# A two-layer image network: ScalarE's copy of B and VectorE's softplus add take other places in the state-space part

## What was changed

On ScalarE the copy of B for the seventh group (`b_psum(c, 6)`) is called before the second half's softplus steps instead of between their exponentials and logarithms. On VectorE the softplus add (`front_delta`) is called between the two scan pairs of the seventh group instead of ahead of that group's scans.

```diff
@@ -2473,9 +2473,9 @@
                 b_psum(c, 5)
                 decay_psum(c, q, 5)
                 decay(c, q, 6)
+                b_psum(c, 6)
                 front_abs(f, qf, 1)
                 front_exp(f, qf)
-                b_psum(c, 6)
                 front_log(f, qf)
                 decay_psum(c, q, 6)
                 decay(c, q, 7)
@@ -2511,8 +2511,10 @@
                     dve.wait_ge(s_du.sem, s_du.at(c, h + 1))
                 nc.vector.tensor_tensor(t0[:, :, :], t0[:, :, :], du[:, q, h, :].unsqueeze(1).broadcast_to([P, 2, CH]), ALU.mult).then_inc(s_m.sem, 1)
 
-            def scan(c, k, fresh):
+            def scan(c, k, fresh, between=None):
                 if c is None:
+                    if between:
+                        between()
                     return
                 g, h = gh(k)
                 dve.wait_ge(s_m.sem, s_m.at(c, k + 1))
@@ -2593,8 +2597,7 @@
                 scan(c, 5, s.fresh_core)
                 times_du(c, q, 6)
                 carry_out(c, 5)
-                front_delta(f, qf)
-                scan(c, 6, s.fresh_core)
+                scan(c, 6, s.fresh_core, lambda: front_delta(f, qf))
                 times_du(c, q, 7)
                 carry_out(c, 6)
                 scan(c, 7, s.fresh_core)
```

## What the kernel has to compute

```python
u = x.transpose(0, 2, 3, 1).reshape(b, h * w, c)          # x: normalized output of layer 0
xs, z = jnp.split(u @ W_in, 2, axis=-1)
xc = silu(causal_depthwise_conv4(xs) + conv_b)
dt, Bm, Cm = jnp.split(xc @ W_xproj, [DT_RANK, DT_RANK + D_STATE], axis=-1)
delta = jax.nn.softplus(dt @ W_dt + b_dt)
A = -jnp.exp(A_log)
def step(hs, inp):
    d_t, B_t, C_t, u_t = inp
    h_new = jnp.exp(d_t[:, :, None] * A) * hs + (d_t * u_t)[:, :, None] * B_t[:, None, :]
    return (h_new, jnp.einsum('bdn,bn->bd', h_new, C_t))
y = (scan of step over the pixels) + xc * D_param
out = (y * silu(z)) @ W_out                                # added to x
```

## Where the time went without the edit

| What | Value |
|---|---|
| time, median of 3 runs | 22984.36 us (22983.6 to 22986.4) |
| profiled execution, its own time | 22969.19 us |
| its span in the profile | 22967.4 us |
| busy in 16000 to 22900 us (6900 us of the state-space part) | VectorE 6654.07, GpSimd 6328.79, TensorE 6132.74, ScalarE 5152.30 us |
| granted TensorE clock in that stretch | 0.95 |

### Profiler output for the unedited kernel

How to read it: one execution, slowest core, us unless ns; L and a number is a source line. 1 busy time by engine, 2 the same in 40 slices (tenths; PEclk the granted TensorE clock), 3 DMA queues, 4 the chain that set the end, 5 groups by cost and what they waited for, 6 DMA issues and landing times.

```text
span 22967.4 us, 318013 instructions
## 1 busy us (share of the span) xinstructions
PE 20376.4 (89%) x97601; PEld 11618.6 (51%) x97601; DVE 19709.6 (86%) x25881; ACT 13584.2 (59%) x20743; POOL 13074.6 (57%) x4861
## 2 busy tenths in 40 slices
PE   4989998999999999888888888888888888888888
PEld 3777777777777777533333333333333333333333
DVE  4767676767676767899999999999999999999999
ACT  2434343434343434477777777777777777777776
POOL 0000000000000000499999999999999999999998
PEclk7999999999999999999999999999999999999999
DMA  3131414141414131444444444444444444444444
GB/s 98 64 117 63 119 61 120 61 121 60 122 59 123 57 117 48 157 167 167 193 167 167 192 168 167 193 167 167 194 167 167 194 167 167 193 167 167 189 167 165
DMA packets 1136131, 3206.91 MB, mean 140 GB/s; under 512 B 345769, under 2 KB 617530, under 8 KB 850106
## 3 DMA queue, kind: packets, MB, share of 16 engines
q1 hardware_dynamic: 1135546, 3199.60, 37.8%
HBM read 2900.83 MB, written 298.46 MB: 139 GB/s over the span
## 4 chain that ended last, share of the span: by engine, by line
PE 36%; DVE 9%; issue 7%; ACT 4%; DMA 2%; DVEq 0%; ACTq 0%; SPq 0%; POOL 0%; POOLq 0%
PE yp L2303 18%; PE pj L2259 9%; DVE hid L2526 5%; DVE hid L2532 3%; PE pj L2288 2%; PE pj L2318 2%; PE pj L2276 2%; PE pj L2267 2%; PE yp L2295 2%; ACT t L2385 1%; DVE delta L2568 1%; DMA bc<-bc_rows 1%; ACT xn L2399 1%; ACT du L2433 1%; ACT du L2441 1%
## 5 line engine op out<-in xcount | busy, mean ns | idle before, releaser
L2634 POOL TENSOR_TENSOR hid<-hid,bc 128x2048 f32<-128x2048 f32 x2048 | 7809.2, 3813 | 924.5 <-DVE carry L2540 921.6
L2303 PE MATMUL yp<-hid,ident 128*128 128x512 f32 x16384 | 7353.9, 598 | 435.9 <-POOL hid L2634 435.9
L1986 POOL TENSOR_TENSOR work<-xpad 128x1320 f32 (+1 forms) x248 | 740.5, 2986 | 8658.6 <-DVE work L1028 4927.8
L2303 PEld LDWEIGHTS yp<-hid,ident 128*128 128x128 f32 x16384 | 3042.8, 189 | 4640.7 <-issue 3962.0
L2526 DVE TENSOR_TENSOR_SCAN hid<-da,carry,t 128x512 f32<-128x512 f32 x3968 | 4858.0, 1266 | 110.9 <-DVE carry L2540 7.6
L2532 DVE TENSOR_TENSOR_SCAN hid<-t,carry,hid 128x512 f32<-128x512 f32 x3968 | 4829.0, 1259 | 31.2 <-ACT t L2374 29.9
L2627 POOL TENSOR_TENSOR hid<-bc,du 128x1024 f32<-128x1024 f32 x2048 | 4094.2, 1999 | 195.5 <-PE yp L2303 169.4
L1748 ACT ACTIVATE work<-bk 128x256 f32<-128x256 f32 (+2 forms) x3696 | 1624.0, 482 | 4348.2 <-PE bk L1367 4105.0
L2374 ACT ACTIVATE t<-delta,v_a 128x512 f32<-128x512 f32 x4096 | 2659.4, 681 | 1572.7 <-DVE hid L2532 1569.7
L2259 PE MATMUL pj<-xn,w_x 128*128 128x512 f32 x4096 | 2374.7, 734 | 1071.9 <-ACT xn L2399 1023.9
L2385 ACT ACTIVATE t<-bc 128x1024 f32<-128x1024 f32 x2048 | 2097.1, 1024 | 1446.5 <-DVE hid L2526 1396.2
(11 more groups left out here) (314 smaller groups left out, 21573.1 us busy)
## 6 DMA issues: line engine op xcount, KB each, us to landing
bc<-bc_rows SPq DMA_DIRECT2D x1024, 2048.0 KB, 7.1
work<-in_shift_d SPq DMA_DIRECT2D x256, 512.0 KB, 4.5
work<-in_x SPq DMA_DIRECT2D x256, 256.0 KB, 2.9
work<-in_x SPq DMA_DIRECT2D x128, 512.0 KB, 5.2
xpad<-in_x SPq DMA_DIRECT2D x32, 2048.0 KB, 12.3
gated<-work SPq DMA_DIRECT2D x256, 256.0 KB, 2.4
region<-gated SPq DMA_DIRECT2D x256, 256.0 KB, 2.7
region<-heads SPq DMA_DIRECT2D x1024, 64.0 KB, 2.3
```

The costliest lines, as they stand in the source:

```text
L2303: m = nc.tensor.matmul(yp[:, h, :], ident[:, :], hid[:, k % 4, n, :], start=False, stop=(g == G - 1 and n == 3), skip_group_check=True)
L2634: nc.gpsimd.tensor_tensor(hid[:, k % 4, :, :], hid[:, k % 4, :, :], bc[:, g, 1, :, :], ALU.mult).then_inc(s_hc.sem, 1)
```

## On the chip

Faster: a run takes 1.0% less time than it did.

The changed kernel took 22739.75 us (median of 3 runs, 22739.02 to 22752.15) against 22984.36 us before: 244.6 us less, a ratio of 0.9896 with a 95% interval of 0.9879 to 0.9914. The forecast was 22,755 us. The profiled execution took 22739.75 us, with a span of 22737.9 us, 229.5 us under that of the profiled execution before.

A forecast was written before the change was run, and what follows sets the result against it. VectorE was taken to set the pace in the state-space part. Removing a 0.99 us wait, less 0.1 us, saves 0.9 times 256 chunks, 230 us, from 22984.36 us: 22,755 us expected, between 22,715 and 22,860.

The forecast's parts named there:

- the one forecast: VectorE's multiply of B by du, seventh group: its wait for ScalarE's copy goes, 253 us at most.
- late through its place in the order: ScalarE's seventh-group copy: buffer free at 47.87, copy began at 50.16 after a TensorE wait and softplus; moved, runs from 47.87.
- the softplus would not end later: ScalarE's softplus: steps start 1.0 us later but lose the copy between them, so logarithms still end near 52.25.
- GpSimd would still be at work: GpSimd after the softplus add: gets its input 1.5 us later, should still be weighing the sixth group.
- all 255.8 us of the multiply's waits: VectorE's multiply of B by du: one seventh-group wait a chunk, 0.99 us times 256, 253 us at most.
- 0.1 us a chunk was taken off: VectorE's scan now directly following the carry step: costs 0.1 us a chunk, leaving 0.9 times 256, 230 us.
- only changes its place: VectorE's 1.28 us softplus add, reached near 53.9 after the seventh group's first scan pair, finds its inputs ready.
- VectorE sets the pace: State-space part: VectorE fills a chunk of about 52.8 us almost without gaps; GpSimd, next fullest, waits 921.6 us for its carries.
- The feared way to a slower time: Add between seventh-group scan pairs delays carry and GpSimd; 0.3 us net a chunk gives 23,060 us; chance of slower 0.03.

## Looking back

### Why the prediction was right in direction and size, and where its steps missed

The main cause is the one forecast: VectorE, in the seventh of a chunk's eight groups, no longer waits for ScalarE's copy of B. Before, it waited there in 247 of the 256 chunks, 217.0 us in all; after, in none. Counted from the start of the sixth group's last scan pair to the start of this multiply, so that the overlap of rows counts too (a multiply that waits for nothing starts some 0.08 us before the row ahead of it ends), the way became 237.3 us shorter over all chunks (837.8 to 600.5), and the whole kernel 244.6 us. With the copy moved alone the kernel was already faster, at 0.9953 of the time before; with the add moved alone it was not (1.0014); with both it stood at 0.9896.

That the copy was late through its place in the order, and not through its buffer, held. Before, the buffer was free at 15047.87 us and the copy began at 15050.16, behind four softplus steps; after, it began 0.04 us after the scans that free the buffer. The Trainium skill's page "PSUM — Partial Sum Buffer" (section "Engine vs sequencer instructions") calls the queues of ScalarE, VectorE and GpSimd strict FIFO. The trace agrees: the 2.29 us delay before went with the order alone.

That the softplus would not end later, though the copy now goes ahead of it, held to within 0.1 us: counted from the end of the sixth group's first scan pair, the logarithms ended after 4.38 us before and 4.47 us after. That GpSimd would still be at work when its input comes later held too: the add ended at 15019.58 us, and GpSimd took the new `delta` at 15021.78, 2.2 us later.

Five steps were off or left out. The first three are terms of the sum, and they partly cancel: that the forecast came within 16 us of the measured time owes something to luck.

- The forecast took all 255.8 us of the multiply's waits for one wait a chunk in the seventh group, and priced it at 0.99 us, as in the one chunk it looked at, times 256: 253 us at most. Only 217.0 us were in seventh groups, 0.77 us in the median one, and those went. Nearly all the rest, 38.4 us, was in the first group of one chunk in each image. There ScalarE's copy itself waits for the load of B's rows, which its place in the seventh group can't help, and the multiply's wait grew to 50.7 us.
- For a scan that now directly follows the carry step, 0.1 us a chunk was taken off. The rows show such a term, of 0.07 us: the add had started 0.07 us after the start of the carry's row, the scan starts 0.12 us after it, and the stretch from the sixth group's carry step to the next group's multiply grew from 5.97 to 6.04 us, 17.8 us over all chunks.
- Two smaller waits of VectorE, for the output projection ahead of the image add and for the second pair's decays, fell by 20.5 us together. The forecast did not have them.
- The add that "only changes its place" was not priced. With the add left in its old place it waits 0.44 us for the logarithms in a chunk, 114.0 us over all; that kernel took 22864.1 us, against 22973.08 for the kernel before on the same chip. About half of the gain hangs on the add's move, though alone it brings nothing: once VectorE stops waiting for the copy, it reaches the add before the logarithms are done.
- "VectorE sets the pace" is too strong as a rule for pricing one wait. With the add moved and the copy put after the logarithms, instead of between exponentials and logarithms, the wait ahead of the multiply grew by 237.6 us and the time by 172.5 us, 73% of it. Here a wait was not worth its full length, since other waits of the same engine became shorter as it grew (31.3 us at the image add, 17.4 us for the decays). Taking the wait away did not lengthen those; they became shorter too, and why they did was not tested.

The feared way to a slower time was that the add, between the two scan pairs, delays the seventh carry and so GpSimd, by 0.3 us net a chunk. The delay is there, at the 0.07 us a chunk named above. With the add's move alone the kernel took about 33 us more than before; 17.8 us of them are this delay, and 14.1 us are three waits of VectorE that grew.

### What to carry to other kernels

When the fullest engine waits for one small step of another, look first at what stands ahead of that step in the other engine's order: a step whose buffer is free and whose result is wanted soon goes ahead of steps whose results are wanted later. Then ask which result the freed engine will want next: of the 217.0 us of waits taken away here, 114.0 us would have come back at the add, if that had not moved behind work that was ready. The Trainium skill's "Perfetto Trace Analysis" (section "Identifying Performance Opportunities") says to find the gaps on the busiest engine and what blocks them, and that a gap that keeps repeating can mean too few buffers; here the gap that repeated in 247 chunks went with the same single buffer, by order alone.

### What the runs showed that was not expected

The two halves of the change do not add up: alone they gave ratios of 0.9953 and 1.0014, together 0.9896. The add's move costs time by itself (17.8 us in the order of the rows) and pays only where the copy no longer holds VectorE back. And a step put 1 us later in a chunk that was already waiting cost less than its wait: 172.5 us of time for 237.6 us more of waiting.
